# Ternary feed-forward weights stored with four contraction chunks side by side

## What was changed

The host stores a unit with four neighbouring chunks per feature: a row of 2048 is now 4 blocks (a) of 128 features (f) of 4 chunks (k), where it was 16 chunks of 128 features. The reduction runs over a and k. The scale is written four times per feature, so that the wide passes still read unbroken rows of 512. A matmul's weights are now every fourth element of a block. The buffers for scales grow, the lower threshold has one buffer instead of two, and the ring has three buffers instead of four, each loaded one unit later.

```diff
-    sc_q = [alloc("sc_q%d" % i, [128, 128], BF16) for i in range(2)]
-    hi_q = [alloc("hi_q%d" % i, [128, 128], BF16) for i in range(2)]
-    lo_q = [alloc("lo_q%d" % i, [128, 128], BF16) for i in range(2)]
+    sc_q = [alloc("sc_q%d" % i, [128, 512], BF16) for i in range(2)]
+    hi_q = [alloc("hi_q%d" % i, [128, 512], BF16) for i in range(2)]
+    lo_q = alloc("lo_q", [128, 512], BF16)
...
-    ring = [alloc("ring%d" % i, [128, KD, 128], BF16, A0 + (128 + 4 * i) * K)
-            for i in range(4)]
+    ring = [alloc("ring%d" % i, [128, 4, 128, 4], BF16, A0 + (128 + 4 * i) * K)
+            for i in range(3)]
...
-                        e.wait_ge(ring_in[n % 4], nth(n, 4))
+                        e.wait_ge(ring_in[n % 3], nth(n, 3))
...
-                        ii = e.matmul(bank(ffn_bank(G)), ring[n % 4][:, k, :],
+                        ii = e.matmul(bank(ffn_bank(G)), ring[n % 3][:, k // 4, :, k % 4],
...
-                            ring_load(2 * t + 3)
+                            ring_load(2 * t + 2)
                     else:
-                        ring_load(2 * t + 4)
+                        ring_load(2 * t + 3)
...
-            for n in range(NGU + 4, NU):
-                e.wait_ge(pj_mm, n - 4 - NGU + 1)
+            for n in range(NGU + 3, NU):
+                e.wait_ge(pj_mm, n - 3 - NGU + 1)
                 ring_load(n)
...
             def wide(t):
-                return t[:, :].rearrange("p (k f) -> p k f", f=128)
+                return t[:, :].rearrange("p (a n) -> p a n", n=512)
 
             def over_k(t):
-                return t[:, :].unsqueeze(1).broadcast_to([128, KD, 128])
+                return t[:, :].unsqueeze(1).broadcast_to([128, 4, 512])
...
                 e.tensor_reduce(psum_q[u % 2][:, :],
                                 u_in[u % 3][:, :].rearrange(
-                                    "p (k f) -> p f k", f=128),
-                                AX.X, AL.add,
+                                    "p (a f k) -> p f a k", f=128, k=4),
+                                AX.XY, AL.add,
                                 apply_absolute_value=True).then_inc(q_red, 1)
...
-                e.tensor_scalar(sc_q[u % 2][:, :], bank(7, 128), 1e-8, None,
-                                AL.max).then_inc(q_sc, 1)
+                e.tensor_scalar(sc_q[u % 2][:, :].rearrange(
+                    "p (f k) -> p f k", k=4),
+                    bank(7, 128).unsqueeze(2).broadcast_to([128, 128, 4]),
+                    1e-8, None, AL.max).then_inc(q_sc, 1)
...
     wu[:NGU] = wgu.reshape(2, 4, 128, 16, 128, KD).transpose(
-        1, 3, 0, 4, 5, 2).reshape(NGU, 128, D)
+        1, 3, 0, 4, 5, 2).reshape(NGU, 128, 4, 4, 128).transpose(
+            0, 1, 2, 4, 3).reshape(NGU, 128, D)
```

More of the change, by code:

```diff
@@ L154, in build_nc @@
     Hb = alloc("Hb", [128, NPAIR, TQ], BF16, A0)
-    ring = [alloc("ring%d" % i, [128, KD, 128], BF16, A0 + (128 + 4 * i) * K)
-            for i in range(4)]
-    silu_s = [alloc("silu%d" % i, [128, 512], BF16, A0 + (144 + i) * K)
+    ring = [alloc("ring%d" % i, [128, 4, 128, 4], BF16, A0 + (128 + 4 * i) * K)
+            for i in range(3)]
+    silu_s = [alloc("silu%d" % i, [128, 512], BF16, A0 + (140 + i) * K)
               for i in range(2)]
-    hsq = [alloc("hsq%d" % i, [128, 512], BF16, A0 + (146 + i) * K)
+    hsq = [alloc("hsq%d" % i, [128, 512], BF16, A0 + (142 + i) * K)
            for i in range(2)]
-    hacc = alloc("hacc", [128, TQ], F32, A0 + 148 * K)
+    hacc = alloc("hacc", [128, TQ], F32, A0 + 144 * K)
     inv_s = hacc
@@ L224, in build_nc @@
         acc_st = sems("acc_st", 3)
-        ring_in = sems("ring_in", 4)
+        ring_in = sems("ring_in", 3)
         gu_mm = sem("gu_mm")
@@ L585, in ring_load @@
                 e.wait_ge(q_st[n % 2], nth(n, 2))
-                e.dma_start(out=ring[n % 4][:, :, :].rearrange(
-                    "p k f -> p (k f)"),
-                    in_=qdram[n, :, :]).then_inc(ring_in[n % 4], 16)
+                e.dma_start(out=ring[n % 3][:, :, :, :].rearrange(
+                    "p a f k -> p (a f k)"),
+                    in_=qdram[n, :, :]).then_inc(ring_in[n % 3], 16)
             e.wait_ge(av1_mm, NH)
-            for n in range(4):
+            for n in range(3):
                 ring_load(n)
@@ L621, in scalar_prog @@
             e.wait_ge(gu_mm, 4 * NPAIR)
-            ring_load(NGU + 3)
+            ring_load(NGU + 2)
             for half in range(2):
@@ L693, in q_scales @@
                                 AL.mult).then_inc(q_sc, 1)
-                e.tensor_scalar(lo_q[u % 2][:, :], sc_q[u % 2][:, :], -0.5,
+                e.tensor_scalar(lo_q[:, :], sc_q[u % 2][:, :], -0.5,
                                 None, AL.mult).then_inc(q_sc, 1)
@@ L706, in q_below @@
                 e.tensor_tensor(wide(u_in[u % 3]), wide(u_in[u % 3]),
-                                over_k(lo_q[u % 2]), AL.is_lt).then_inc(q_t, 1)
+                                over_k(lo_q), AL.is_lt).then_inc(q_t, 1)
             def q_sign(u):
@@ L1053, in host_prep @@
     wu[:NGU] = wgu.reshape(2, 4, 128, 16, 128, KD).transpose(
-        1, 3, 0, 4, 5, 2).reshape(NGU, 128, D)
+        1, 3, 0, 4, 5, 2).reshape(NGU, 128, 4, 4, 128).transpose(
+            0, 1, 2, 4, 3).reshape(NGU, 128, D)
     wu[NGU:] = wp.reshape(NT, 128, 4, 128, KD).transpose(
-        0, 2, 3, 4, 1).reshape(NU - NGU, 128, D)
+        0, 2, 3, 4, 1).reshape(NU - NGU, 128, 4, 4, 128).transpose(
+            0, 1, 2, 4, 3).reshape(NU - NGU, 128, D)
     attn = {n: np.asarray(inputs["L0_attn_" + n])
```

## What the kernel has to compute

```python
w_g = w.reshape(-1, 64)
scale = clip(mean(abs(w_g)), 1e-8)
q = clip(round(w_g / scale), -1, 1)          # w_hat = q * scale
gate, up = split(xn @ w_hat_gate_up.T)       # 2 x 8192 features
h = silu(gate) * up
ffn = rms_norm(h) @ w_hat_proj.T             # back to 2048 features
```

## Baseline

| what | value |
|---|---|
| time, median of 3 runs (lowest to highest) | 2854.48 us (2853.45 to 2859.35) |
| time of the profiled execution; its span | 2858.0 us; 2856.4 us |
| busy: TensorE matmul, VectorE, ScalarE | 2336.0, 2237.5, 505.4 us |
| mean granted TensorE clock of the slowest core | 0.926 |
| weight load of a gate/up matmul (L462), mean | 98 ns |
| each of the four wide passes (L701 to L717), mean | 1218 to 1226 ns |
| scale of a unit (L689), mean | 280 ns |
| VectorE multiply by a scalar (L757), bf16, 256 and 512 elements, mean | 286 and 353 ns |
| ring load, 512 KB, median from issue to landing | 6.2 us |

### Its profile

One profiled execution on the slowest core, in us unless ns is written; L12 is line 12 of the kernel. 1 busy time (PEld: TensorE's weight loads), 2 busy tenths in 40 slices (PEclk: granted clock), 3 DMA queues, 4 the chain that ended last, 5 costly groups with the idle time before them and its releaser, 6 DMA issues.

```text
span 2856.4 us, 31852 instructions; the slowest of 8 cores (2834.4 to 2856.4 us)
## 1 busy us (share of the span) xinstructions
PE 2336.0 (82%) x10820; PEld 1082.4 (38%) x10820; DVE 2237.5 (78%) x2372; ACT 505.4 (18%) x726; POOL 135.5 (5%) x260
## 2 busy tenths in 40 slices
PE   1698977767666657577999999999999978877799
PEld 0244433323333323233444444444444433333344
DVE  3678977555655556699999999999999999999941
ACT  0111255333333333100111111111111100000000
POOL 0000010000000000010000000000000000000000
PEclk9999999888888878699999999999999999999999
DMA  9967878545545555599766766766666677777742
GB/s 202 257 140 163 166 147 179 102 86 122 96 89 121 96 118 94 143 227 238 182 164 167 173 163 168 172 162 168 178 166 160 174 172 193 180 194 187 182 156 74
DMA packets 299182, 451.15 MB, mean 158 GB/s; under 512 B 197776, under 2 KB 206352, under 8 KB 296464
## 3 DMA queue, kind: packets, MB, share of 16 engines
q0 software_dynamic: 36864, 134.23, 33.4%
q1 hardware_dynamic: 225296, 205.82, 24.1%
q10 hardware_dynamic: 36864, 109.07, 11.1%
HBM read 411.30 MB, written 125.83 MB: 188 GB/s over the span
## 4 chain that ended last, share of the span: by engine, by line
PE 46%; DVE 24%; issue 12%; DMA 11%; SPq 3%; ACT 2%; DVEq 0%; ACTq 0%; POOL 0%; POOLq 0%
PE PS L462 31%; DVE psum_q L680 10%; PE PS L491 4%; DMA PT<-Pb 4%; PE PS L379 4%; DVE nmax L737 3%; DVE u_in L706 3%; DVE u_out L711 3%; SPq L917 3%; DMA u_in<-wu 3%; PE PS L325 2%; ACT Pb L553 2%; PE PS L351 2%; DMA xr<-x_cols 1%; PE PS L295 1%
## 5 line engine op out<-in xcount | busy, mean ns | idle before, releaser
L462 PE MATMUL PS<-XT_own,ring 128*128 128x512 bf16 x4096 | 897.3, 379 | 0.0
L680 DVE TENSOR_REDUCE psum_q<-u_in 128x128 f32<-128x2048 bf16 x192 | 698.2, 3637 | 38.2 <-DMA u_in<-wu 38.2
L462 PEld LDWEIGHTS PS<-XT_own,ring 128*128 128x128 bf16 x4096 | 401.0, 98 | 465.3
L491 PE MATMUL PS<-Hb,ring 128*128 128x512 bf16 x2048 | 471.9, 392 | 0.0
L737 DVE TENSOR_REDUCE nmax<-PS 128x1 f32<-128x256 f32 (+7 forms) x128 | 173.3, 1354 | 189.4 <-PE PS L358 189.4
L491 PEld LDWEIGHTS PS<-Hb,ring 128*128 128x128 bf16 x2048 | 206.6, 101 | 248.7 <-issue 30.1
L711 DVE TENSOR_TENSOR u_out<-u_out,u_in 128x2048 bf16<-128x2048 bf16 x192 | 235.1, 1224 | 18.6 <-DVE u_in L706 0.5
L717 DVE TENSOR_TENSOR u_out<-u_out,sc_q 128x2048 bf16<-128x2048 bf16 x192 | 235.1, 1224 | 18.3
L701 DVE TENSOR_TENSOR u_out<-u_in,hi_q 128x2048 bf16<-128x2048 bf16 x192 | 235.3, 1226 | 13.5
L706 DVE TENSOR_TENSOR u_in<-u_in,lo_q 128x2048 bf16<-128x2048 bf16 x192 | 233.8, 1218 | 0.0
L278 PE MATMUL PS<-psum_q,block_s 128*128 128x128 f32 x384 | 83.9, 302 | 167.3 <-DVE sc_q L689 166.2
(11 more groups left out here) (55 smaller groups left out, 1493.4 us busy)
## 6 DMA issues: line engine op xcount, KB each, us to landing
u_in<-wu POOLq DMA_DIRECT2D x192, 512.0 KB, 6.5
qdram<-u_out SPq DMA_DIRECT2D x192, 512.0 KB, 7.3
ring<-qdram ACTq DMA_DIRECT2D x192, 512.0 KB, 6.2
xf<-x_rows SPq DMA_DIRECT2D x16, 1024.0 KB, 6.9
wqk<-wqk POOLq DMA_DIRECT2D x32, 512.0 KB, 8.2
wv_s<-wv POOLq DMA_DIRECT2D x16, 512.0 KB, 17.6
vdram<-vst ACTq DMA_DIRECT2D x64, 128.0 KB, 5.7
Vg<-vdram SPq DMA_DIRECT2D x4, 2048.0 KB, 9.4
```

The lines of the kernel that those rows point to most:

```text
L462: ii = e.matmul(bank(ffn_bank(G)), ring[n % 4][:, k, :], XTo[:, k, half * 512:half * 512 + 512], start=(k == 0), stop=(k == KD - 1))
L491: ii = e.matmul(bank(ffn_bank(G)), ring[n % 4][:, k, :], Hb[:, 16 * b + k, half * 512:half * 512 + 512], start=(b == 0 and k == 0), stop=( ...
L680: e.tensor_reduce(psum_q[u % 2][:, :], u_in[u % 3][:, :].rearrange("p (k f) -> p f k", f=128), AX.X, AL.add, apply_absolute_value=True).th ...
```

## Expected

TensorE was taken to bound gate and up, VectorE the projection. Savings of 38 us in the projection, 13 in attention and output projection and 6 at the start made 57 us: 2797 us, between 2765 and 2850.

## Timing with the edit

The kernel now needs 2.5% less time.

The kernel after took 2788.36 us (median; the one before 2856.91 us beside it). The ratio is 0.9746, with a 95% interval of 0.9711 to 0.9782: 69 us faster. On another chip the same kernel gave a ratio of 0.9731 (0.9692 to 0.9770). Executions in which one die showed a lower granted clock than the other are left out of what follows (two with 0.89 on one die remain in the ratio of the run with stepped weights alone), and the profile of the run with the short reduction alone, taken in such a moment, is read on cores 0 to 3.

What follows compares the result with a forecast made beforehand.

Steps and rivals of the forecast that it cites:

- The net per unit: Per weight unit: reduction about 1.4 us less, wider scale 681 ns for 280, two halved scales 0.1 us more each; net 0.8 us less.
- Projection, 38 us forecast: Projection: VectorE is the bound, so the saving on 48 quantised units, all on the path, gives 38 us.
- Gate and up, nothing forecast: Gate and up: TensorE is the bound, busy 300.00 of 300 us, so faster VectorE work can give nothing.
- Attention and output projection, 13 us forecast together: Attention and output projection: 16 units each, partly behind DMA and the softmax chain; about half the saving counts, 13 us.
- half: Attention and output projection: the share of their 32 units' saving expected to count, giving 13 us.
- The start, 6 us forecast: First stretch, 32 units: VectorE busy only 214.38 of 300 us, TensorE's share near; 6 us counted.
- Stepped weights, the feared loss: Feed-forward weight loads, 98 ns, outgrow matmuls of about 218 ns; at 240 ns gate and up lose 90 us, kernel 2890 us.
- The ring of three: Weight unit buffers: three still leave two units of matmuls, some 13 us, for a load of 6.2 us.

## Review

### Why the prediction was right

**The sum.** The prediction took 57 us off the time, to 2797 us, and 2788.36 us were measured. The 57 us were 38 in the projection, 13 in attention and the output projection, 6 at the start, none in gate and up. The stages of the traces give 70, of which, rounded, 39, 18, 12 and none. The largest part and the zero were right for the reason given; the two others were estimates without a row for their size, and their misses, 5 and 6 us, are small beside the whole.

**The main cause.** VectorE's reduction of each weight unit reads runs of four neighbours instead of single elements 256 bytes apart, and takes 2278 ns instead of 3637 ns. With only the order of the reads undone in the new kernel the reduction took 3673 ns and the kernel 2941 us, 3.1% slower than before the change. With only a short reduction put into the old kernel it took 0.9618 of the old time, about 2745 us. The whole change stands between, at 2788 us.

**The net per unit.** The prediction set 1.4 us less for the reduction against 0.6 us more for the scales, 0.8 us net. Measured were 1.36 less and 0.60 more. In the projection, units follow each other every 8.38 us in place of 9.17. A row of the old profile with an equal number of unbroken elements, 2292 ns, gave the size of the reduction to 1%, and a multiplication of 512 elements out of PSUM, 681 ns, that of the scale. Both were analogies: the first of the two rows reads f32 out of PSUM, where the reduction of a unit reads bf16 out of SBUF.

The Trainium skill, in "VectorE: DVE Perf Modes", section "The perf-mode tier table", says that a reduction has no faster mode than one element per cycle, whatever its type. The trace agrees as far as it goes: 2278 ns for bf16 in SBUF and 2291 ns for f32 in PSUM. On why the old order was slower, the Trainium skill, in "SBUF — State Buffer", section "Door 1: The DMA port swizzle", speaks of lines of 16 bytes, each of which needs at least two reads in a row to be had at full rate. The orders that were run fit it: eight and four reads per line at 2279 and 2278 ns, one at 3637 and 3673 ns. No trace shows the lines themselves, so this reason is not shown, only that the order of the reads is what counts.

**Projection, 38 us forecast, 39 measured** (590.4 to 551.0 us). VectorE is the bound there, 287 of 300 us busy against 243 for TensorE, so 48 units at 0.8 us fall on the path in full. With the short reduction and the old narrow scales the stage took 528.6 us: the repeated scales cost 22 us.

**Gate and up, nothing forecast, 903.2 to 902.9 us.** TensorE was taken as the bound, and is: 300.00 of 300 us busy before and 298.10 after, at clock 1.00. VectorE's saving shows only as its wait, 76.2 us in place of 6.3. The slack is thin: with the reads scattered again and the wide scales kept, VectorE had 289 of 300 us of work, TensorE fell to 290 and the stage took 948.5 us. VectorE's share alone does not tell the two apart, for it was 288 of 300 us in the kernel before as well.

**Attention and output projection, 13 us forecast together, 18 measured**, with both parts off. The prediction let half of the saving of these 32 units count. That "half" was an average of two stages that do not behave alike, and it is luck that the two errors partly cancel. Attention gave 19 us of at most 22 (16 x 1.36): its reduction stands right before a reciprocal that the softmax chain needs, whereas the scale stands before a wait of 5 to 7 us for TensorE and costs nothing that the runs can tell: 658.0 us with the narrow scales, 661.9 and 659.2 in two runs with the wide ones, all on cores 0 to 3. When the reads were scattered again, with the wide scales still there, attention went back to 677.9 us, near the 680.6 us before. The output projection gave nothing: 162.3 to 162.9 us. VectorE had been busy for 149 of 160 us in it before, but transfers, with a DMA share of 0.97, stood right behind: its wait for the rows of x went from 2.2 to 19.1 us. With the weight loads of the stage made small, that wait was gone and the stage took 145.4 us.

**The start, 6 us forecast, 12 measured** (498.4 to 486.1 us). The prediction read the stretch from 300 to 600 us, in which VectorE is busy for 214 us and TensorE for 235. That stretch mixes runs of units paced by VectorE with the queries and the beginning of attention, so its average did not give the size. With the short reduction alone, the stage took 474.1 us, 24 less; with the wide scales and scattered reads, 511.2, or 13 more. So of the 32 x 1.36 = 44 us that VectorE saves there a little over half counts, and of the 32 x 0.60 = 19 us that the scales add about two thirds. Which of the units these are stays open.

**Stepped weights, the feared loss.** They were forecast to be hidden unless they outgrow a matmul of about 218 ns. The load went from 98 to 113 ns and stays hidden. In the old kernel with stepped loads alone, gate and up took 903.3 us against 903.2, and the mean span of the eight cores 2841.7 us against 2841.4. The ratio of the slowest cores in that run, 1.0040 (1.0004 to 1.0075), would by itself have said otherwise, but two of its seven executions carry most of the excess, and no stage that loads stepped weights was longer. The ring of three cost nothing that the stages show; it was not run by itself.

### What to carry to other kernels

A reduction over a strided axis can be slow by the order of its reads alone: compare its row with that of a reduction of the same number of neighbouring elements, and if it is slower, change the layout where it is free (here on the host) rather than the engine. Price what the new layout asks of others (here wider scales and stepped weight loads) stage by stage, since the same 0.6 us was hidden in attention and cost 22 us over the projection. In a stage where transfers stand close behind the busiest engine, a faster engine gives nothing.

### What had not been expected

Taking every fourth bf16 element as a weight column lengthened the load by 15%, from 98 to 113 ns, with the matmul's spacing unchanged. The Trainium skill, in "SBUF — State Buffer", section "Door 1: The DMA port swizzle", counts a step of up to 8 bf16 elements as free. The load's duration here says not quite, though the kernel's time does not show it.

The slowest core's time varies more than the mean of the cores: 2843 to 2869 us over 13 executions of the kernel before, while the mean span over its eight cores stayed between 2837 and 2844 us. An effect of 0.4% could be ruled out by stages and means where the ratio could not do it.
